# A fused cross-attention and mixture-of-experts kernel: ScalarE's and VectorE's work of a pair of slots in another order

## The diff under test

The relu of the experts' hidden layer and three of ScalarE's copies, as well as the high part of q, go one slot later, behind that slot's exponentials. On VectorE the first layernorm and the normalising of the heads go behind the row maximum of slot 0, 1 or 5, the rest of q behind that of slot 3, and the second layernorm ahead of the copy of the maxima in slot 9. The logits go from slot 12 to 13, the routing softmax from 13 to 14, and `add_experts` to a later place in its slot. TensorE's program, SyncE's and GpSimd's are the same.

```diff
 # ScalarE
+                    if p and slot == 3:
+                        high_part(p, q_mm, q_scratch_out, q_parts, S, q1_ready)
                     if a and slot == 6:
                         copy_v(a)
+                    if c and slot == 11:
+                        copy_x2T(c)
+                    if c and slot - 1 in HIDDEN_SLOTS:
+                        relu(c, HIDDEN_SLOTS[slot - 1], spare=not a)
+                    if d and slot - 1 in LATER_HIDDEN_SLOTS:
+                        relu(d, LATER_HIDDEN_SLOTS[slot - 1], spare=not a)
                     if c and slot == 3:
                         copy_heads(c, 1)
+                    if c and slot == 7:
+                        copy_normed(c)
                     if b and slot == 11:
                         copy_heads(b, 0)
-                    if c and slot in HIDDEN_SLOTS:
-                        relu(c, HIDDEN_SLOTS[slot], spare=not a)
-                    if d and slot in LATER_HIDDEN_SLOTS:
-                        relu(d, LATER_HIDDEN_SLOTS[slot], spare=not a)
-                    if p and slot == 2:
-                        high_part(p, q_mm, q_scratch_out, q_parts, S, q1_ready)
-                    if c and slot == 6:
-                        copy_normed(c)
-                    if c and slot == 10:
-                        copy_x2T(c)
                     if c and slot == 13:
                         route_exp(c)
 # VectorE
                     if p and slot == 0:
                         statistics(p, ln1_step)
-                    if p and slot == 1:
+                    if a:
+                        reduce_max(a, slot, spare=experts_idle(c, slot))
+                    if p and slot == 0:
                         layernorm(p, rstd1_ready, rstd1, xn, xnT_mm, xn_ready)
                     if p and p.first and slot in (1, 4):
                         fill_values(slot // 4)
-                    if a:
-                        reduce_max(a, slot, spare=experts_idle(c, slot))
-                    if c and slot == 0:
+                    if c and slot == 1:
                         normalise(c, 0)
                     if b and slot == 1:
                         copy_maxT(b, 1)
-                    if d and slot in ADD_SLOTS:
-                        add_experts(d, ADD_SLOTS[slot])
...
-                    if p and slot == 2:
+                    if p and slot == 3:
                         rest(p, q1_ready, q_parts, q_rest, S, q_low_ready, q_rest_ready)
-                    if c and slot == 4:
+                    if c and slot == 5:
                         normalise(c, 1)
                     if a and slot == 7:
                         negate_max(a, 0)
                     if c and slot == 8:
                         residual(c)
                         statistics(c, ln2_step)
+                    if c and slot == 9:
+                        layernorm(c, rstd2_ready, rstd2, xn2, xn2T_mm, xn2_ready)
                     if a and slot == 9:
                         copy_maxT(a, 0)
-                    if c and slot == 9:
-                        layernorm(c, rstd2_ready, rstd2, xn2, xn2T_mm, xn2_ready)
-                    if c and slot == 12:
+                    if c and slot == 13:
                         logits(c)
-                    if c and slot == 13:
+                    if d and slot in ADD_SLOTS:
+                        add_experts(d, ADD_SLOTS[slot])
+                    if c and slot == 14:
                         route_softmax(c)
-                    if c and slot == 14:
                         route_choose(c)
```

## The program it belongs to

```python
def block(x, ctx, mask):                      # x [8, 256, 128], ctx [8, 512, 128]
    q = split_heads(layernorm(x) @ WQ.T)      # 16 heads of width 8
    k = split_heads(ctx @ WK.T)
    v = split_heads(ctx @ WV.T)
    s = where(mask, -inf, q @ k.T / sqrt(8))
    a = nan_to_zero(softmax(s)) @ v
    x = x + tanh(g_xattn) * (merge_heads(a) @ WO.T)
    return x + tanh(g_ffn) * moe(layernorm(x))

def moe(x):                                   # 8 experts, 128 -> 256 -> 128
    p = softmax(x @ Wg)
    top_p, top_i = top_k(p, 2)
    return sum over the two experts e in top_i of p[e] * (relu(x @ W1[e] + b1[e]) @ W2[e] + b2[e])
```

## Baseline

| | before |
|---|---|
| median of 3 runs | 437.24 us (435.85 to 440.08) |
| profiled execution, its own time | 438.63 us |
| its span | 436.8 us |
| TensorE matmul busy | 361.0 us, 83% |
| VectorE busy | 276.3 us, 63% |
| ScalarE busy | 222.1 us, 51% |
| GpSimd busy | 46.5 us, 11% |
| chain that ended last, by engine | PE 51%, DVE 20%, ACT 13%, issue 11% |
| exponentials (L808), 256 of them | 139.3 us, 599 ns each |
| row maxima (L919), 107 + 21 of them | 130.5 + 25.6 us, 1220 ns each |

### Its profile

The page is one execution under the profiler, slowest core; times in us unless marked ns, Lnnn a source line. Parts: engine busy times, 40 slices in busy tenths (PEclk is TensorE's granted clock), DMA queues, the critical chain, the costliest instruction groups (busy, mean ns, idle before and its releaser), DMA issues.

```text
span 436.8 us, 8805 instructions
## 1 busy us (share of the span) xinstructions
PE 361.0 (83%) x3059; PEld 223.9 (51%) x3059; DVE 276.3 (63%) x655; ACT 222.1 (51%) x474; POOL 46.5 (11%) x65
## 2 busy tenths in 40 slices
PE   2459989879889888988699888988898988897764
PEld 1336554334455554555456545655565555566543
DVE  5536988865886768676556777687668723234322
ACT  1200057654666666666536665666576665743331
POOL 4330021120012001200111001200000000000000
PEclk9785999998999999999959999999999999999999
DMA  6555245115104201430114101510010000000000
GB/s 178 167 198 128 84 161 185 55 51 168 39 3 137 96 4 38 121 110 3 39 45 131 56 10 43 160 56 1 18 51 3 11 5 2 2 14 0 13 1 12
DMA packets 26775, 28.37 MB, mean 65 GB/s; under 512 B 2472, under 2 KB 21808, under 8 KB 26480
## 3 DMA queue, kind: packets, MB, share of 16 engines
q1 hardware_dynamic: 26736, 27.88, 20.3%
HBM read 17.25 MB, written 10.62 MB: 64 GB/s over the span
## 4 chain that ended last, share of the span: by engine, by line
PE 51%; DVE 20%; ACT 13%; issue 11%; DMA 2%; SPq 1%; DVEq 1%; POOL 1%; ACTq 0%; POOLq 0%
PE ffn_bank L707 11%; DVE row_max L919 9%; PE ffn_bank L689 8%; ACT h_sb L844 6%; ACT probs L808 5%; PE mx_bank L689 4%; DVE acc L1026 4%; PE st_bank L583 4%; PE bank L605 4%; PE mx_bank L538 4%; PE st_bank L707 4%; PE bank L548 2%; PE bank L513 2%; DVE xn L905 2%; PE bank L503 1%
## 5 line engine op out<-in xcount | busy, mean ns | idle before, releaser
L808 ACT ACTIVATE probs<-st_bank 128x512 f32<-128x512 f32 x256 | 139.3, 599 | 44.6 <-PE st_bank L583 44.5
L919 DVE TENSOR_REDUCE row_max<-mx_bank 128x2 f32<-128x1024 f32 x107 | 130.5, 1220 | 44.9 <-PE mx_bank L538 44.8
L605 PE MATMUL bank<-probs,v_sb 128*32 128x256 f32 x1024 | 70.2, 393 | 0.0
L844 ACT ACTIVATE h_sb<-ffn_bank,b_sb 128x256 f32<-128x256 f32 x84 | 35.3, 471 | 66.1 <-PE ffn_bank L689 66.1
L707 PE MATMUL ffn_bank<-w_sb,h_sb 128*128 128x128 f32 x400 | 56.7, 285 | 10.6 <-DVE acc L1026 10.6
L583 PE MATMUL st_bank<-q_stack,k_stack 50*128 50x256 bf16 x512 | 52.6, 276 | 14.6 <-ACT probs L808 14.0
L707 PEld LDWEIGHTS ffn_bank<-w_sb,h_sb 128*128 128x128 f32 x400 | 49.6, 194 | 20.0 <-issue 19.2
L538 PE MATMUL mx_bank<-k_stack,q_stack 48*128 48x512 bf16 x214 | 43.0, 395 | 14.0 <-DVE row_max L919 8.7
L689 PE MATMUL ffn_bank<-xn2T,w_sb 128*128 128x256 f32 x168 | 44.2, 386 | 0.0
L583 PEld LDWEIGHTS st_bank<-q_stack,k_stack 50*128 50x128 bf16 x512 | 15.4, 94 | 55.7 <-ACT probs L808 33.5
L605 PEld LDWEIGHTS bank<-probs,v_sb 128*32 128x32 f32 x1024 | 27.1, 110 | 30.0 <-issue 18.1
(11 more groups left out here) (95 smaller groups left out, 342.3 us busy)
## 6 DMA issues: line engine op xcount, KB each, us to landing
k_stack<-k_scratch SPq DMA_DIRECT2D x32, 192.0 KB
k_scratch<-k_parts SPq DMA_DIRECT2D x8, 384.0 KB, 2.6
q_stack<-q_scratch SPq DMA_DIRECT2D x32, 96.0 KB
ctx_sb<-in_ctxT SPq DMA_DIRECT2D x8, 256.0 KB, 2.8
k_scratch<-k_parts SPq DMA_DIRECT2D x8, 256.0 KB, 2.9
w_sb<-in_w SPq DMA_DIRECT2D x2, 1024.0 KB
q_scratch<-q_parts SPq DMA_DIRECT2D x8, 192.0 KB, 2.9
mask_sb<-in_mask SPq DMA_DIRECT2D x8, 128.0 KB, 5.4
```

The source lines that it names most:

```text
L605: mm = pe.matmul(av_bank[VW * jj:VW * (jj + 1), (g % 2) * S:(g % 2 + 1) * S], v_sb[b.par][:, ch, 4 * g + jj, :], probs[:, g % 2, unit, jj ...
L808: act.activation(probs[:, g % 2, u % 4, j, :], st_bank[:, j, :], ACT.Exp, scale=SCALE).then_inc(probs_ready, 1)
L844: act.activation(h_sb[:, x_ % 4, ch, :], bank_x[:, ch * S:(ch + 1) * S], ACT.Relu, bias=b1_sb[:, x_, ch:ch + 1]).then_inc(h_ready, 1)
L919: dve.tensor_reduce(row_max[:, qt, :, i], source[:, :, :], AX_X, ALU.max).then_inc(mx_read, 1)
```

## On the chip

New time over old: 1.039, so slower.

The changed kernel takes 455.0 us (median of 4 runs, 454.04 to 466.82) against 437.1 us before. The ratio is 1.039, with a 95% interval of 1.033 to 1.046: 3.9% slower. The profiled execution took 455.09 us, with a span of 453.3 us against 436.8 us. In some executions of every kernel TensorE spends more time at half clock; all medians in this document are of all runs, and the ratios leave the most disturbed runs out.

What follows compares the result with a forecast made beforehand. TensorE was taken as nearly full, idling only for ScalarE's exponentials and VectorE's adds. Five steps at about +1.8 us give +9 us, less 2.5 us at the end, net about +6 us: 442.5 us, range 433.5 to 448.5.

Steps and rivals of the forecast that it cites:

- Who waits is exchanged: TensorE, 100 to 340 us: 8.5 us idle for exponentials and 8.7 us for adds into acc; nothing removed, only who waits changes.
- The cost of a full step, +1.8 us: Per step of 16 slots: 2.9 us of later VectorE work against 1.05 us gained, about +1.8 us.
- Adds behind the second layernorm and a copy (slot 9): Slot 9: layernorm (0.58 us) and copy of the maxima (0.27 us) ahead of adds TensorE already awaited 0.60 us: +0.9 us.
- The routing one slot later (slots 13 to 15): From slot 13: logits enter a stretch where VectorE is the limit, softmax precedes the last maximum: +0.95 us to next step.
- The heads normalised behind the row maximum of slot 1: Slot 1: normalise goes behind the maximum and ahead of the adds, costing +0.4 us.
- The same move in slot 5: Slot 5: normalise goes behind the maximum and ahead of the adds, costing +0.65 us.
- The gain of a full step, 1.05 us: After slots 7 and 11 the 0.42 us exponential gaps go, plus 0.2 us for slot 3's row maximum: about 1.05 us.
- The end gives 2.5 us back: Last stretch, without row maxima: the same exponential gaps should give about 2.5 us in all.
- Five steps have all the work: The five steps with all the work, at about +1.8 us each, cost +9 us.
- The strongest way to the other side: TensorE's work ahead of the expert product hides the adds' delay: about 429 us; chance of over 1% faster 0.22.

## Review

### Why the prediction was right in its direction and too small in its size

The main cause: VectorE's new order makes TensorE wait. With all its moves but one (the rest of q) taken back, the kernel took 434.9 us in place of 455.0 us. With VectorE's order alone changed and ScalarE's as before, the ratio to before was 1.043, where the whole change has 1.039. In the trace TensorE's waits for the adds into `acc` rose from 10.6 to 20.0 us, and waits of 10.0 us for the normalised heads (`att_n`) are new, against 11.0 us fewer for the exponentials.

442.5 us was forecast, slower, with a range up to 448.5 us. It was 455.0 us. The forecast charged five full steps of the pipeline with 1.8 us each (9 us) and took off 2.5 us for the end, which is +6.5 us; it called that about 6, and 442.5 us is 5.3 us above the 437.2 us of before. The profiled spans differ by 16.5 us, 10.0 us more than the sum.

**The step that failed** is the count of where the change costs: nothing for the step in which the pipeline fills, the same 1.8 us for each of five full steps, and a gain at the end. The runs showed 3.7 us up to the first residual, 12.5 us in the five stretches behind it (2.5, 2.1, 1.9, 2.2, 3.9) and a loss of 0.3 us at the end. So 3.7, 3.5 and 2.8 us were missing. Point by point:

- **Who waits is exchanged.** Right. The prediction set ScalarE's gaps against waits for VectorE's adds and found the second dearer; the trace shows that exchange.
- **The cost of a full step, +1.8 us.** Near, but in part by luck. The steps that end with batches 1, 2 and 3 grew by 2.1, 1.9 and 2.2 us. The cost was put at 2.9 us and the gain at 1.05 us; both were about 0.5 us too high, and that cancels. Adds behind the second layernorm and a copy (slot 9) were put at 0.9 us, close to the 0.58 and 0.27 us of the two; put back ahead of them, the step became 0.7 us shorter, since from start to start the two take 0.51 and 0.20 us. The routing one slot later (slots 13 to 15) was put at 0.95 us; put back it was 0.6 us. The heads normalised behind the row maximum of slot 1 were put at 0.4 us; from the first maximum scores of the step to the expert product of slot 2 it took 8.07 us after and 7.38 us before, so 0.7 us. The same move in slot 5 was put at 0.65 us and never put back alone; from the maximum scores of slot 4 to the expert product of slot 6 it took 7.82 us, and 7.34 us with all of VectorE's moves but the rest of q taken back, so about 0.5 us. These add up to 2.5 us.
- **The gain of a full step, 1.05 us.** Too high. With ScalarE's order and the rest of q alone a step became only 0.44 us shorter. Where the gap for the exponentials closes, TensorE meets the next wait: 0.23 us for the copy of the transposed heads, now behind the exponentials too, and 0.86 us for `acc`, where it was 0.60 us.
- **The end gives 2.5 us back.** Wrong. The step of batch 5, the last with exponentials, grew by 0.5 us in the changed kernel, and with ScalarE's order without VectorE's by 0.3 us. After it another 0.2 us came back. In the step of batch 5 the waits for the exponentials did fall, from 3.3 to 1.1 us. But the relu and a copy are behind the exponentials as well, and TensorE now waits for them, three times 0.33 us for the relu and 0.50 us for the copy of the heads; and the waits for `acc` rose from 1.4 to 2.0 us. One of the waits for the relu, in the changed kernel:

```profile
375.44 1.16 PE L707 MATMUL ffn_bank<-w_sb,h_sb 128*128 128x128 f32 x8 [0.33 <-ACT h_sb L844]
```

- **Five steps have all the work.** The costs were counted only in the five steps in which all of `a` to `d` are at work. But the heads are normalised in every step with a `c`, and the first of these, which has no adds yet, lost more than any full one by this. TensorE waited 2.40 us for `att_n` where it had not waited, and by the residual of batch 0 the kernel was 3.7 us late, 1.4 us of it from the longer time at half clock behind that wait. With slots 0 and 1 put back the whole kernel took 449.2 us.
- **What no row could give.** The last full step, that of batch 4, grew by 3.9 us. In it TensorE ran at half clock for 3.4 us, behind waits of 0.57 and 0.90 us. One second product and hidden layer took 3.5 us from their start to the transposes behind them, where they took 1.9 us before. So 1.6 us of the 3.9 us are this. The sum of the prediction had no term for the clock.

The strongest way to the other side was that TensorE's own work would hide the delay of the adds. It did not. Only in slot 1 was a part taken in, the 0.57 us for which TensorE had waited for the row maximum right behind. With VectorE's order alone the waits for the exponentials stayed at 14.0 us, so they took in nothing.

What is not settled is how much of the slowdown belongs to the clock. In the two profiled executions the mean granted clock was the same, 0.959, with 36 and 37 us at half clock, but the stretches lay elsewhere. As an estimate from the rows, they cost 1.4 us up to the first residual and 1.6 us in the step of batch 4, and gave back about 0.3 us in that of batch 2, where the kernel before had 10.2 us at half clock and the changed one 6.8 us: some 2.7 of the 16.5 us. In other runs the stretches lie at other places, and no kernel held them fixed.

### What to carry to other kernels

On an in-order engine that others wait for, an operation put "behind the important one" can cost its consumer nearly the whole of the important one. Here the 0.8 us of normalising went behind 1.2 us of row maximum, and TensorE waited 1.11 us in each of four steps and 2.40 us in the first; 0.57 us of the 1.11 us it had waited right behind before. So list, for each operation moved later, who takes its result next and whether that engine already waits there. Price a move in every stage of a pipeline that runs the operation, also in the filling and draining ones. And when several engines are reordered by one change, move producer and consumer together: ScalarE's order alone took 439.2 us beside 437.7 us before, and 434.9 us beside 438.3 us when VectorE's rest of q, which reads its result, was moved with it.

### What the runs showed of the hardware

TensorE's granted clock fell to half, 1.2 of 2.4 GHz, in short stretches that differ from kernel to kernel and from run to run. In the changed kernel one of them follows the wait of 2.40 us (the stretch from 87 to 91 us, and then from 91 to 97 us):

```profile
core 0: us, PE busy (x) PEld busy (x) DVE busy (x) ACT busy (x) POOL busy (x), PEclk, DMA share, GB/s
87.00:91.00 4.00, 1.60 (x16) 0.83 (x12) 2.68 (x8) 0.87 (x2) 0.20 (x1) 1.00 0.00 1
91.00:97.00 6.00, 5.54 (x32) 1.97 (x30) 2.67 (x3) 2.31 (x6) 0.43 (x2) 0.55 0.10 29
```

TensorE was busy 1.6 of 4 us and then had a clock of 0.55. In the kernel before it was busy 3.04 us in the first stretch and had a clock of 1.00 in the second. The product with `v` took 1.94 us there in place of 1.07 us. The Trainium skill, page "TensorE: Matmul & The Clock Gate", "Part 1: The HAM clock gate (the "warmup" mystery)", says of the engine that "the default state is throttled, and activity releases the throttle"; this pair of stretches agrees with it. The wait alone does not decide when: the kernel before came to half clock a little later, for 3.4 us from 97.5 us on, behind a wait of 1.49 us for the rest of k, and with slot 9 put back the stretch began at 88.8 us, before the wait of 2.40 us had ended.

How much a kernel's time moves with this was larger than expected. With VectorE's order alone, six runs of one program went from 456.2 us at a mean granted clock of 0.962 to 470.3 us at 0.923. Worked out from that, the time at half clock (twice the missing share of the span) went from 35 to 72 us and cost 14 us, some 0.4 us each. The profiled kernels before and after had 36 and 37 us of it. A swing of 14 us is more than the pieces of some 3 us which two of the experiments were to measure; that is why these were read from single steps of the trace.

On VectorE an instruction can start before the one ahead of it has ended: the adds came 0.71 us later behind a layernorm of 0.58 to 0.60 us and a copy of 0.27 us (211.91 to 212.62 us with VectorE's order alone). A sum of durations is a little too high there.
